# Causal attention with feature 0 of the normalized input folded into the weights, and the freed row used for biases and maxima

### Which function is being tuned?

```python
y = jnp.einsum('bnd,hde->bhne', x, Wkqv) + bkqv[None, :, None, :]     # x is layer-normalized; 16 heads
k, q, v = y[..., :Dm], y[..., Dm:2 * Dm], y[..., 2 * Dm:]             # Dm = 128; v has 8 columns a head
A = jnp.einsum('bhnd,bhmd->bhnm', q, k) / jnp.sqrt(jnp.float32(Dm))
A = jnp.where(mask[None, None], A, -jnp.inf)
A = jax.nn.softmax(A, axis=-1)
sa = jnp.einsum('bhnm,bhmd->bnhd', A, v).reshape(Bm, Nm, Dm)
return sa @ Wp + bp
```

### What does the change do?

The mean of the weights' feature 0 is used up front: since normalized features add up to zero, column 0 of the weights is subtracted from the other columns, and feature 0 of `xn` is set to one. Row 0 of the value weights then carries the value bias, and feature 0 of the folded query weights the query bias. The evictions of the projections lose their bias and handle 512 columns at once. Row 0 of `t_hi` receives minus the maxima by a DMA, so the three matmuls of `shifted` add them and the fourth goes. The transposed maxima use the bank `ps_x` and not `ps_o`, two slots of the schedule move, and the bias preparation changes.

```diff
@@ CAUSAL_AT
-    shift=73,
-    keep_shift=75,
+    shift=67,
+    keep_shift=69,
@@ attention, queue of SyncE
+                def keep_shift(b, p):
+                    sp.wait_ge(shift_set, b + 1)
+                    sp.dma_start(t_hi[p][0:1, :, :].bitcast(F32), neg_max[:, :].bitcast(F32)).then_inc(shift_in, 16)
@@ end of GpSimd's queue of the plain attention
+                if later is not None:
+                    later.center(pool)
@@ ScalarE, project
+                    if causal:
+                        act.copy(t_hi[p][:, 2 * u:2 * u + 2, :], ps_p[u % 2][:, :].rearrange("p (h q) -> p h q", q=SEQ)
+                                 ).then_inc(proj_hi, 1)
+                        return
@@ VectorE
+                    dve.memset(xn[:, :, 0:1], 1.0).then_inc(consts_set, 1)
...
-                        last = dve.tensor_scalar(xn[:, c, :], x_res[:, t, :], mean, scl, ALU.subtract, ALU.mult)
+                        last = dve.tensor_scalar(xn[:, c, first_col:], x_res[:, t, first_col:], mean, scl, ALU.subtract, ALU.mult)
...
+                        heads = slice(2 * u, 2 * u + 2)
+                        dve.tensor_tensor(t_lo[p][:, heads, :], ps_p[u % 2][:, :].rearrange("p (h q) -> p h q", q=SEQ),
+                                          t_hi[p][:, heads, :].bitcast(F32), ALU.subtract).then_inc(proj_lo, 1)
...
-                        behind(dve, st_done, HEADS * b)
-                        for n in range(2):
-                            last = dve.tensor_copy(neg_max[n * QUAD:n * QUAD + HEADS, n, :], ps_o[0:HEADS, 0:SEQ])
-                        last.then_inc(shift_set, 1)
+                        behind(dve, shift_in, 16 * b)
+                        dve.tensor_copy(neg_max[:, :], ps_shift[0:HEADS, 0:SEQ]).then_inc(shift_set, 1)
@@ TensorE, v, shift_ and shifted
+                        behind(pe, shift_set, b)
...
-                    behind(pe, o_kept, GROUPS * b)
+                    if causal:
+                        behind(pe, res_done, CH * (b - 1))
...
-                        pe.wait_ge(shift_set, b + 1 if causal else 2 * b + 2)
+                    if h == 0 and causal:
+                        pe.wait_ge(shift_in, 16 * b + 16)
...
-                        three(both, x_hi[p][:, keys], x_lo[p][:, keys], t_hi[p][:, pair:pair + 2, q],
-                              t_lo[p][:, pair:pair + 2, q], last=False)
-                        last = pe.matmul(both, pick[:, pair // 2:pair // 2 + 1].to_broadcast([SHIFT_ROWS, P]),
-                                         neg_max[:, :, q], start=False, stop=True)
+                        last = three(both, x_hi[p][:, keys], x_lo[p][:, keys], t_hi[p][:, pair:pair + 2, q],
+                                     t_lo[p][:, pair:pair + 2, q])
@@ CausalWeights
+    def center(self, pool):
+        pool.wait_ge(self.loaded, 9 * 16)
+        pool.tensor_tensor(self.wv[:, :], self.wv[:, :], self.wv_row0[:, :], ALU.subtract).then_inc(self.v_centered, 1)
+        half = HEADS // 2
+        for w in (*self.wkT, self.wqT[:, 0:half, :], self.wqT[:, half:, :]):
+            pool.tensor_tensor(w[:, :, 1:], w[:, :, 1:], w[:, :, 0:1].to_broadcast([P, half, P - 1]), ALU.subtract
+                               ).then_inc(self.centered, 1)
+        pool.wait_ge(self.centered, 4)
+        for w in self.wkT:
+            pool.memset(w[:, :, 0:1], 0.0).then_inc(self.centered, 1)
+        pool.tensor_copy(self.wqT[:, :, 0:1], self.bq[:, :].unsqueeze(2)).then_inc(self.centered, 1)
...
-    def key_biases(self, pe, bank):
-        pe.wait_ge(self.loaded, 9 * 16)
-        for h in range(HEADS):
-            pe.matmul(bank[:, self.C + h:self.C + h + 1], self.key_weights(h), self.bq[:, h:h + 1], start=True, stop=True)
@@ experts, the block of the normalization's statistics
-            if beside is not None:
-                work["tensor"] = lambda pe: beside.key_biases(pe, ps_l)
```

More of the change, by code:

```diff
@@ L138, in attention @@
 def attention(nc, kept, causal, x_res, mean_var, rstd, stats, cst, ident, ident_bf, causal_bf, weights, split_w=None,
-              later_loads=None, ready=None, first=None):
+              later=None, ready=None, first=None):
     scale = float((D if causal else DH) ** -0.5)
@@ L163, in attention @@
         if causal:
-            w_hi, w_lo, wv_hi, wv_lo, wo, bv, bo, bias, u_bias = (
-                ready.w_hi, ready.w_lo, ready.wv_hi, ready.wv_lo, ready.wo, ready.bv, ready.bo, ready.bias, ready.u_bias)
+            w_hi, w_lo, wv_hi, wv_lo, wo, bo = ready.w_hi, ready.w_lo, ready.wv_hi, ready.wv_lo, ready.wo, ready.bo
             layer_norm_stats(nc, sem, x_res, mean_var, stats, rstd[:, :], {})
@@ L231, in attention @@
             t_lo = [sb(f"t_lo{p}", [P, HEADS, SEQ], F32R) for p in TWO]
-            SHIFT_ROWS = QUAD + HEADS
-            neg_max = sb("neg_max", [SHIFT_ROWS, 2, SEQ], F32R)
+            neg_max = sb("neg_max", [HEADS, SEQ], F32R)
             u_row = [sb(f"u_row{p}", [P, CH, HEADS], F32) for p in TWO]
-            pick = sb("pick", [SHIFT_ROWS, HEADS // 2], F32R)
             m_row = sb("m_row", [P, HEADS, CH], F32)
@@ L249, in attention @@
         ps_p = [bank(f"ps_p{i}") for i in TWO]
+        ps_shift = ps_x if causal else ps_o
         consts_set = sem("consts_set")
@@ L262, in attention @@
         if causal:
-            m_done, cut_begun, cut_done, zeroed = sem("m_done"), sem("cut_begun"), sem("cut_done"), sem("zeroed")
+            m_done, cut_begun, cut_done, shift_in = sem("m_done"), sem("cut_begun"), sem("cut_done"), sem("shift_in")
         else:
@@ L266, in attention @@
         probs_ready = cut_done if causal else exp_done
-        N_CONST = 7 if causal else 5
+        N_CONST = 6 if causal else 5
         AT = CAUSAL_AT if causal else PLAIN_AT
@@ L322, in attention, with _ @@
         with nc.Block() as block:
-            if later_loads is not None:
-                block.sync(later_loads)
+            @block.sync
+            def _(sp):
+                if later is not None:
+                    later.load(sp)
+                def keep_shift(b, p):
+                    sp.wait_ge(shift_set, b + 1)
+                    sp.dma_start(t_hi[p][0:1, :, :].bitcast(F32), neg_max[:, :].bitcast(F32)).then_inc(shift_in, 16)
+                if causal:
+                    pipeline(dict(center=nothing, norm=nothing, low=nothing, v=nothing, project=nothing, spread_k=nothing,
+                                  scores=nothing, split=nothing, shifted=nothing, values=nothing, end=nothing,
+                                  shift=nothing, keep_shift=keep_shift), sp.Fori)
             @block.gpsimd
@@ L383, in project @@
                         behind(act, k_spread, HEADS * b)
+                    if causal:
+                        act.copy(t_hi[p][:, 2 * u:2 * u + 2, :], ps_p[u % 2][:, :].rearrange("p (h q) -> p h q", q=SEQ)
+                                 ).then_inc(proj_hi, 1)
+                        return
                     for r in range(2):
                         src = ps_p[u % 2][:, r * SEQ:(r + 1) * SEQ]
[L386 to L389, removed]
+                        if u < 2:
                             dst, n, col = k_all[0:3 * QUAD, 2 * u + r, :].bitcast(F32R), 3 * QUAD, GROUPS + 2 * u + r
@@ L445, in _ @@
                 if causal:
[L446 to L451, removed]
+                    dve.memset(xn[:, :, 0:1], 1.0).then_inc(consts_set, 1)
+                first_col = 1 if causal else 0
                 def center(b, p):
@@ L468, in v @@
                     dve.wait_ge(v_done, b + 1)
+                    if causal:
+                        both = ps_x[:, 0:CH * V_COLS].rearrange("p (c n) -> p c n", n=V_COLS)
+                        for c in range(CH):
+                            dve.tensor_copy(v_st[p][:, c, :, 0:DH], both[:, c, 0:P].rearrange("p (h d) -> p h d", d=DH))
+                        dve.tensor_copy(u_row[p][:, :, :], both[:, :, P:]).then_inc(v_ready, 1)
+                        return
                     for c in range(CH):
@@ L472, in v @@
                                                  bv[:, :].rearrange("p (h d) -> p h d", d=DH), ALU.add)
[L473 to L476, removed]
                     last.then_inc(v_ready, 1)
@@ L618, in shift_ @@
                     pe.wait_ge(shift_ready, b + 1)
-                    behind(pe, o_kept, GROUPS * b)
+                    if causal:
+                        behind(pe, res_done, CH * (b - 1))
+                    else:
+                        behind(pe, o_kept, GROUPS * b)
                     for c in range(CH):
-                        last = pe.transpose(ps_o[0:HEADS, c * P:(c + 1) * P], shift[p][:, :, c], ident)
+                        last = pe.transpose(ps_shift[0:HEADS, c * P:(c + 1) * P], shift[p][:, :, c], ident)
                     last.then_inc(shift_t_done, 1)
@@ L625, in shifted @@
                     n = HEADS * b + h
-                    if h == 0:
-                        pe.wait_ge(shift_set, b + 1 if causal else 2 * b + 2)
```

(49 more changed lines are left out.)

### What does the profiler show before the change?

One profiled execution on the slowest core, in us unless ns is written; L12 is line 12 of the kernel. 1 busy time (PEld: TensorE's weight loads), 2 busy tenths in 40 slices (PEclk: granted clock), 3 DMA queues, 4 the chain that ended last, 5 costly groups with the idle time before them and its releaser, 6 DMA issues. The chain is left out here.

```text
span 932.0 us, 17525 instructions
## 1 busy us (share of the span) xinstructions
PE 777.4 (83%) x5362; PEld 597.5 (64%) x5363; DVE 524.6 (56%) x1466; ACT 386.3 (41%) x907; POOL 333.1 (36%) x485
## 2 busy tenths in 40 slices
PE   2788888887859999916999999999999952999991
PEld 1666666654848888815767676676775541888881
DVE  4757777772565555556446455554554146555553
ACT  5266666665313333323245344343443321333332
POOL 2635555550245666400111212212111203666641
PEclk9979999998759999967599999999999955999996
DMA  9300000000101111130000000000000010111115
GB/s 321 138 1 1 1 0 0 0 1 6 49 13 43 44 45 42 34 98 1 1 1 2 1 1 1 0 0 0 0 0 0 1 54 9 44 46 42 44 35 145
DMA packets 23936, 29.49 MB, mean 32 GB/s; under 512 B 4048, under 2 KB 19920, under 8 KB 23376
## 3 DMA queue, kind: packets, MB, share of 16 engines
q1 hardware_dynamic: 18768, 18.38, 6.2%
q0 software_dynamic: 5120, 10.50, 4.3%
HBM read 20.47 MB, written 8.39 MB: 31 GB/s over the span
## 5 line engine op out<-in xcount | busy, mean ns | idle before, releaser
L365 POOL TENSOR_SCALAR_AFFINE_SELECT cw_probs<-cw_probs 128x256 f32<-128x256 f32 x128 | 52.0, 406 | 236.0 <-ACT cw_probs L404 236.0
L404 ACT ACTIVATE cw_probs<-c_ps_st 128x512 f32<-128x512 f32 (+1 forms) x128 | 62.8, 491 | 115.1 <-PE c_ps_st L639 115.1
L1277 POOL DMA_INDIRECT y_dram<-m_ys,m_dst_row x80 | 78.7, 984 | 69.2 <-DVE m_ys L1227 69.2
L1188 ACT COPY m_hid_t<-m_ps 128x256 f32<-128x256 f32 x80 | 29.8, 372 | 156.3 <-PE m_ps L1147 156.3
L506 DVE TENSOR_REDUCE a_row_max<-a_ps_s 128x2 f32<-128x512 f32 x128 | 84.8, 685 | 17.0 <-PE a_ps_s L612 15.3
L823 POOL DMA_INDIRECT m_xs<-xn_dram,m_src_row x80 | 77.4, 968 | 46.2 <-issue 20.7
L1155 PEld LDWEIGHTS m_ps<-down_w,m_hid_t 128*128 128x128 f32 x640 | 82.9, 191 | 10.7 <-issue 4.6
L494 DVE SCALAR_TENSOR_TENSOR c_t_lo<-c_ps_p,cw_bias,c_t_hi 128x256 fp32r<-128x256 f32 x128 | 56.0, 479 | 58.4 <-ACT c_t_hi L393 58.3
L1155 PE MATMUL m_ps<-down_w,m_hid_t 128*128 x640 | 85.1, 276 | 1.3 <-DVE m_hid_t L1219 1.3
L347 POOL TENSOR_TENSOR a_k_st<-a_k_all,consts 96x256 fp32r<-96x256 f32 x128 | 73.7, 611 | 29.2 <-DVE a_k_all L494 29.2
L408 ACT ACTIVATE a_probs<-a_ps_st 128x512 f32<-128x512 f32 x128 | 73.2, 597 | 17.5 <-PE a_ps_st L643 15.8
(11 more groups left out here) (245 smaller groups left out, 1965.6 us busy)
## 6 DMA issues: line engine op xcount, KB each, us to landing
m_y<-y_dram SPq DMA_DIRECT2D x16, 256.0 KB, 5.0
gate_lo<-in_gate_w SPq DMA_DIRECT2D x1, 2048.0 KB, 9.9
up_lo<-in_up_w SPq DMA_DIRECT2D x1, 2048.0 KB, 14.4
down_w<-in_down_w SPq DMA_DIRECT2D x1, 2048.0 KB, 18.8
xn_dram<-m_xn SPq DMA_DIRECT2D x8, 256.0 KB, 2.4
m_xs<-xn_dram,m_src_row POOLq DMA_INDIRECT x80, 2.6
y_dram<-m_ys,m_dst_row POOLq DMA_INDIRECT x80, 2.3
cw_probs<-in_c_wqT SPq DMA_DIRECT2D x1, 1024.0 KB, 14.7
```

What stands on the lines that cost most here:

```text
L404: act.activation(probs[:, slot:slot + 2, at:at + width], ps_st[h % 2][:, 0:2 * width].rearrange("p (n q) -> p n q", q=width), ACT.Exp, sca ...
L1277: pool.indirect_dma_start(out=y_dram[:, :], out_offset=bass.IndirectOffsetOnAxis(ap=dst_row[:, t - 2:t - 1], axis=0), in_=ys[(t - 2) % RIN ...
```

### How long did it take before?

| | before |
|---|---|
| time, median of 3 runs (lowest to highest) | 933.2 us (929.82 to 939.59) |
| span of the profiled execution | 932.0 us |
| TensorE matmul / VectorE / ScalarE / GpSimd busy | 83% / 56% / 41% / 36% |

### What was expected?

The prediction took TensorE as the limit in the causal stage and summed 933 - 39 (removed matmuls) - 5 (key biases) + 12 (handovers) = 901 us, range 888 to 917.

### Did it help?

The edit saved 6.7% of the run time.

The kernel became faster: 869.42 us (median of 4 runs, 868.77 to 870.92) against 931.51 us (926.77 to 939.59, 4 runs). The ratio is 0.933, with a 95% interval of 0.9268 to 0.9392. The profiled executions have spans of 867.5 and 932.0 us, 64.5 us apart.

A forecast was written before the change was run, and what follows sets the result against it.

The forecast's parts named there:

- the size of the removed work: Causal stage, TensorE: dropping the 48-row matmuls removes 0.73 us a pair, 47 us over 64 pairs, taken as 36 to 42 us.
- a switch between kinds of matmul that stays: Causal stage, TensorE: part of the 48-row matmuls' 0.42 and 0.31 us intervals remains, so less than 47 us is saved.
- The cost of the handover of the maxima: Last maximum to first shifted score: a DMA of 2 to 2.4 us adds 1.3 to 1.8 us, 8 times, 10 to 14 us.
- The key biases: Outside the causal stage: VectorE waited 5.35 us for TensorE's key-bias block; 5 us of that counted as saved.
- The centring of the weights on GpSimd: End of the first attention, where GpSimd had no work left: the added centring should hide.
- The rival of the prediction: Causal stage: handovers cost 4.3 us each (34 us), only streamed columns go (20 us): 942 us; chance 0.03 slower by over 1%.

### Why was the prediction too cautious?

**The main cause.** The kernel became 62 us faster chiefly because the matmul that added the maxima used 48 rows among matmuls of 128 rows. With that one matmul widened to 128 rows, and nothing else changed, the kernel before fell from 937.68 to 884.5 us (ratio 0.9468). A matmul of zeros on 48 rows, put back at the same place in the kernel after, took that from 869.42 to 954.47 us, of which eight longer steps explain 67 us; the same one on 128 rows took it only to 894.04 us.

**The step that failed: the size of the removed work.** The prediction added up the distance from the 48-row matmul's start to the next start, 0.42 us for 512 columns and 0.31 us for 256, which makes 47 us in all. It then took off 5 to 11 us, as part of this would be a switch between kinds of matmul that stays, and came to 36 to 42 us. Measured were 66 to 67 us over eight batches: putting a 48-row matmul back lengthened a steady step of the kernel after by 8.42 us, from 30.76 to 39.18 us, and the parts measured one by one add up to 8.30 us. This one term is some 27 of the 32 us by which the forecast of 901 us missed.

Two things were wrong in it. The matmul also cost its neighbours time, which does not stand in its own row: the matmul ahead took 0.32 us where two equal matmuls are 0.23 us apart, and the 128 columns behind it took 0.17 us where the kernel after shows 0.07 us. With the matmul widened to 128 rows, those ahead became 1.48 us a step shorter and those behind 0.94 us, 19 us over eight batches. The row ahead was in the timeline of the kernel before: 667.65, 667.88 and 668.20 us are the starts of two equal matmuls and of the 48-row one, 0.23 and 0.32 us apart. And of a switch that stays, little is left. In the kernel after, the last of the three matmuls of 256 columns takes 0.12 us to the next start, and 0.21 us ahead of value products, three times in a step: 0.27 us a step, 2 us in all.

The Trainium skill says in TensorEngine Tiling (Array Packing), section Tiling Modes, under Key Properties, that "Changing tiling mode (not just tile) drains the TensorE". The traces show 0.09 to 0.10 us lost on either side of a 48-row matmul of 512 columns, beside the 0.19 us by which it was itself dearer; whether this is such a drain, none of these runs shows. The Trainium skill says in TensorE: Matmul & The Clock Gate, section Why this matters for your kernels, that a single matmul on 32 rows takes the time of one on 128. Among 128-row matmuls this case measured 0.42 us for 48 rows against 0.23 us for 128; a matmul by itself was not run.

**The cost of the handover of the maxima: right in size, in part by luck.** Forecast were 1.3 to 1.8 us a batch, from a first shifted score that starts 3.5 to 4 us after the last maximum, behind a DMA of 2 to 2.4 us. Measured were 3.55 us in a steady step (before: 2.18 us) and a landing of 2.1 us. Two runs with the same matmul of 128 rows, one in the kernel before (a step of 32.16 us) and one in the kernel after (33.58 us), put the rest of the change at +1.42 us a step, 11 us in all. But the DMA is only half of it: with the DMA left out, and the maxima with it, a step at the full clock was 0.69 us shorter, and the kernel took 867.32 us, 2 us less. The larger wait, 1.34 us, lies ahead of the transposes of the maxima, which were moved up in the schedule, while the DMA ends a wait of 0.42 us. The prediction held that TensorE's queue had little work for the DMA's flight; it had the work that used to stand ahead of the transposes.

**The key biases: right.** VectorE's wait after the statistics fell from 5.35 to 0.88 us, 4.5 us for the forecast 5. The centring of the weights on GpSimd hid, as expected: it ended at 212.9 us, and GpSimd was next needed at 238.6 us.

**Not foreseen: the clock.** The step from the first batch's maxima to the second's took 43.36 us before and 31.27 us after, 12.1 us apart where the other steps differ by 6.9. In the kernel before TensorE ran at a granted clock of 0.50 from 443 to 467 us, in the kernel after at 0.51 from 435 to 449 us. That is 4 to 5 us more of the gain, as 16 value products, about 0.8 us, fall outside the second window with the moved slots. It is not shown to be the change's doing. In the kernel before with the matmul on 128 rows and nothing else changed, this step took 32.25 us; and seven further runs of the kernel before lay either at 927 to 929 us, with a mean granted clock of 0.906 to 0.912, or at 938 to 939 us, with 0.893 to 0.901. The windows of these two steps, kernel before and kernel after (the granted clock is the third column from the end):

```profile
449.00:492.36 43.36, 42.72 (x250) 30.12 (x250) 19.20 (x60) 16.95 (x38) 7.37 (x18) 0.79 0.00 1
```

```profile
441.55:472.82 31.27, 29.08 (x218) 23.68 (x218) 17.09 (x49) 15.10 (x29) 7.39 (x18) 0.88 0.01 2
```

**The sum as measured.** A steady step: -5.48 us for the 48 rows, -2.82 us for the fourth matmul's columns, +1.42 us for the rest of the change, together -6.88 us, times eight -55 us. With -4.5 us for the key biases and -4 to -5 us for the clock that makes about -64 us, against -64.5 us between the two spans. Part of this agreement cancels out. By stage the spans differ by 7.4 us up to the first batch's maxima, 3 us more than the key biases, by 12.1 us in the first step, by 41.2 us in the six behind it, and by 3.8 us in what is left, where the eighth batch should have brought 6.9 us.

**The rival of the prediction**, that only the time of the columns themselves would go and each handover would cost 4.3 us, named 942 us; both halves of it fell: the columns are 2.82 of the 8.30 us a step that went, and the rest of the change with the handover cost 1.42 us.

### What carries over to other kernels?

Read the price of a TensorE instruction from start to start, and look at the instruction ahead of it and the one behind as well: in this kernel a matmul on 48 rows among matmuls of 128 put 2.4 us a step into their rows, beside the 2.8 us in its own. A short contraction among full ones may be cheaper padded with zero rows; here widening 48 rows to 128 brought the whole kernel to 0.947 of its time. No other number of rows was tried. Before a whole operation is folded away, try what is unusual in its form alone: that one edit brought the kernel to 0.947 of its time, and the far larger change to 0.933.

### What did the runs show that was not expected?

The granted clock fell between its levels (1.00 and 0.50 of 2.4 GHz) in the middle of a stage in which TensorE had no long gap. In the kernel after without the DMA it was at 0.50 from 566 to 568 us, just behind a wait of 1.34 us for the shift, and at 1.00 again from 570 us; the step ahead of it, with a like wait of 1.42 us, kept 1.00:

```profile
566.00:568.00 2.00, 2.00 (x19) 0.76 (x18) 0.84 (x2) 0.50 (x2) 0.00 (x0) 0.50 0.00 0
568.00:570.00 2.00, 2.00 (x12) 1.86 (x13) 0.59 (x3) 0.26 (x2) 0.00 (x0) 0.80 0.00 0
570.00:572.00 2.00, 2.00 (x19) 2.00 (x19) 0.77 (x2) 1.45 (x3) 0.76 (x2) 1.00 0.00 0
```

So part of what the missing DMA saved was lost again to the clock. What sets the fall off in one step and not in the next stays open.
